# Graph attention over 400,000 edges: the weighting takes its exponentials from PSUM

## The diff under test

ScalarE takes the exponentials of a step twice. The first, new one goes to the first 32 columns of the PSUM bank that held the step's gathered q, and the weighting on VectorE reads it from there; it needs no wait for the segment sum of two steps ago. The second goes to `wgt` as before, for TensorE alone, under a semaphore of its own. TensorE gathers the q of two steps on into the same bank once the weighting is done, where before it waited for the clip.

```diff
--- before.py
+++ after.py
@@ -156,6 +156,7 @@
         decoded = sem("decoded")
         acc_zero = sem("acc_zero")
         ring_ready, near_ready, oh_ready, t_ready, ohT_ready = (sem(n) for n in ("ring_ready", "distance_ready", "onehot_ready", "transposed", "onehotT_ready"))
+        cols_ready = sem("weights_in_sbuf")
         q_ready, seg_ready, exp_ready = sem("q_gathered"), sem("seg_summed"), sem("exp_ready")
         att_done, w_done, acc_done = sem("att_clipped"), sem("weighted"), sem("accumulated")
         gathered = [sem(f"kv_gathered_{n}") for n in range(4)]
@@ -322,6 +323,10 @@
 
         SUM_BANK = bank(7)
 
+        def exp_bank(j):
+
+            return bank(2 + j % 2)[:, 0:G * H]
+
         CLAMPED = "each packed block is the minimum of itself and NB - 1, taken on the chip"
 
         def has(q):
@@ -621,10 +626,11 @@
 
             def exps(q, j, first2):
                 act.wait_ge(att_done, q + 1)
+                act.activation(exp_bank(j), att[:, j % 2, :], ACT.Exp).then_inc(exp_ready, 1)
                 if not first2:
                     act.wait_ge(seg_ready, q - 1)
                 a = att[:, j % 2, :].rearrange("p (g h) -> p g h", g=G)
-                act.activation(wgt[:, j % 2, :, D:WD], a, ACT.Exp).then_inc(exp_ready, 1)
+                act.activation(wgt[:, j % 2, :, D:WD], a, ACT.Exp).then_inc(cols_ready, 1)
 
             def move_T(q, j, first2):
                 act.wait_ge(t_ready, q + 1)
@@ -788,14 +794,14 @@
                 at = places(packed, D)
                 pe.wait_ge(ohT_ready, q + 1)
                 if not first2:
-                    pe.wait_ge(att_done, q - 1)
+                    pe.wait_ge(w_done, q - 1)
                 for t in range(G):
                     ins = pe.matmul(bank(2 + j % 2)[:, t * D:(t + 1) * D], onehotT[:, j % 2, t * P:(t + 1) * P],
                                     q_nodes[:, bass.ds(at[t], D)], start=True, stop=True)
                 ins.then_inc(q_ready, 1)
 
             def segment_sum(q, j, first2):
-                pe.wait_ge(exp_ready, q + 1)
+                pe.wait_ge(cols_ready, q + 1)
                 pe.wait_ge(w_done, q + 1)
                 if not first2:
                     pe.wait_ge(acc_done, (q - 1) * G)
@@ -1072,7 +1078,7 @@
                 dve.wait_ge(exp_ready, q + 1)
                 w = wgt[:, j % 2, :, 0:D].rearrange("p g (h e) -> p g h e", h=H)
                 v = kv[:, j % 4, :, D:KV].rearrange("p g (h e) -> p g h e", h=H)
-                e = wgt[:, j % 2, :, D:WD].unsqueeze(3).to_broadcast([P, G, H, HD])
+                e = exp_bank(j).rearrange("p (g h) -> p g h", g=G).unsqueeze(3).to_broadcast([P, G, H, HD])
                 dve.tensor_tensor(w, v, e, ALU.mult).then_inc(w_done, 1)
 
             def accumulate(q, j, t, at, first):
```

## The program it belongs to

```python
q = (x[src] @ qTrans).reshape(e, 8, 16)
k = (x[dst] @ kTrans).reshape(e, 8, 16)
v = (x[dst] @ vTrans).reshape(e, 8, 16)
expAtt = exp(clip(einsum('ehd,ehd->eh', q, k), -10, 10))
attNorm = segment_sum(expAtt, src)[src]
res = segment_sum(expAtt / (attNorm + 1e-8) * v, src) + x
out = layernorm(x + layernorm(res) * ln_scale + ln_bias)
# x: 12500 x 128 float32; src, dst: 400000 edges
```

## The kernel as it stood

| what | before |
|---|---|
| median of three runs | 4798.28 us (4793.31 to 4799.53) |
| profiled execution: its own time / its span | 4792.04 us / 4790.3 us |
| granted TensorE clock, share of full | 0.81 |
| busy: VectorE / GpSimd / TensorE / ScalarE | 75% / 70% / 62% / 61% |
| gathers issued by GpSimd | 3320, mean 977 ns |
| weighting, L1076, and products, L1060 | 830 each, mean 686 ns |
| exponentials, L627 | 830, mean 229 ns |
| chain that ended last, by engine | DVE 26%, DMA 24%, POOL 20%, issue 17% |

### Its profile

One profiled execution on the slowest core, in us unless ns is written; L12 is line 12 of the kernel. 1 busy time (PEld: TensorE's weight loads), 2 busy tenths in 40 slices (PEclk: granted clock), 3 DMA queues, 4 the chain that ended last, 5 costly groups with the idle time before them and its releaser, 6 DMA issues.

```text
span 4790.3 us, 89585 instructions
## 1 busy us (share of the span) xinstructions
PE 2971.6 (62%) x17447; PEld 2651.1 (55%) x17448; DVE 3580.3 (75%) x8750; ACT 2916.8 (61%) x8562; POOL 3356.8 (70%) x3388
## 2 busy tenths in 40 slices
PE   1276666666666666666666666666666666666640
PEld 1245555556656566556566666666566666656640
DVE  9977888888888888887666666666666666666678
ACT  8757777777555555555555555555555555555545
POOL 0006777777777777777777777777777777777766
PEclk7588889888888878888888888888888888887875
DMA  1043333333333333333333333333333333333323
GB/s 37 16 124 100 101 101 101 102 101 101 102 101 102 100 99 100 102 100 100 101 105 105 105 105 105 105 105 105 105 105 105 105 105 105 105 104 105 105 85 90
DMA packets 213197, 473.44 MB, mean 99 GB/s; under 512 B 55546, under 2 KB 106230, under 8 KB 212982
## 3 DMA queue, kind: packets, MB, share of 16 engines
q0 software_dynamic: 159360, 435.37, 31.5%
q1 hardware_dynamic: 53622, 35.58, 2.5%
HBM read 451.49 MB, written 19.25 MB: 98 GB/s over the span
## 4 chain that ended last, share of the span: by engine, by line
DVE 26%; DMA 24%; POOL 20%; issue 17%; PE 5%; DVEq 4%; ACT 4%; POOLq 1%; SPq 0%; ACTq 0%
DMA kv<-kv_rows,ring_idx 23%; POOL kv L489 20%; DVE prod L1060 7%; DVE att L1064 7%; DVE acc L1084 3%; DVEq L333 2%; DVE keys L894 2%; DVE wgt L1076 2%; DVE keys L895 2%; DVEq L340 1%; PE psum L805 1%; DVE att L1069 1%; ACT keys L677 1%; PE psum L793 1%; ACT ring_loc L605 1%
## 5 line engine op out<-in xcount | busy, mean ns | idle before, releaser
L489 POOL DMA_INDIRECT kv<-kv_rows,ring_idx x3320 | 3244.5, 977 | 1165.8 <-issue 841.7
L783 PE MATMUL psum<-ident,onehot 128*128 128x128 f32 x3320 | 645.2, 326 | 1213.8 <-ACT onehot L620 1211.5
L1084 DVE TENSOR_TENSOR acc<-acc,psum 128x136 f32 x3320 | 981.3, 296 | 513.3 <-issue 266.0
L805 PE MATMUL psum<-wgt,onehot 128*128 128x136 f32 x6640 | 1239.5, 344 | 173.6 <-DVE acc L1084 154.0
L805 PEld LDWEIGHTS psum<-wgt,onehot 128*128 128x128 f32 x6640 | 1114.2, 245 | 236.8 <-DVE acc L1084 155.9
L793 PE MATMUL psum<-q_nodes,onehotT 128*128 x6640 | 1147.1, 328 | 57.9 <-ACT onehotT L633 36.0
L783 PEld LDWEIGHTS psum<-ident,onehot 128*128 128x128 f32 x3320 | 423.4, 162 | 1368.3 <-ACT onehot L620 1358.3
L793 PEld LDWEIGHTS psum<-q_nodes,onehotT 128*128 128x128 f32 x6640 | 1047.7, 239 | 106.6 <-issue 94.1
L614 ACT ACTIVATE distance<-iota,ring_loc 128x128 bf16<-128x128 bf16 x3320 | 1054.3, 388 | 2.7 <-DVE keys L1048 2.6
L1060 DVE TENSOR_TENSOR prod<-kv,psum 128x512 f32<-128x512 f32 x830 | 569.7, 686 | 543.9 <-DMA kv<-kv_rows,ring_idx 498.4
L633 ACT ACTIVATE onehotT<-psum 128x512 f32<-128x512 f32 x830 | 493.4, 594 | 628.2 <-PE psum L783 625.4
(11 more groups left out here) (110 smaller groups left out, 1190.4 us busy)
## 6 DMA issues: line engine op xcount, KB each, us to landing
kv<-kv_rows,ring_idx POOLq DMA_INDIRECT x3320
kv_rows<-wgt SPq DMA_DIRECT2D x98, 128.0 KB, 1.7
kv<-in_x SPq DMA_DIRECT2D x26, 448.0 KB, 4.5
out<-keys SPq DMA_DIRECT2D x13, 448.0 KB, 3.2
src_later<-in_src SPq DMA_DIRECT2D x1, 859.0 KB, 8.3
keys<-in_dst SPq DMA_DIRECT2D x1, 859.0 KB, 7.9
kv<-in_x SPq DMA_DIRECT2D x2, 384.0 KB, 3.6
acc<-in_src SPq DMA_DIRECT2D x1, 703.5 KB, 4.4
```

The lines of the kernel that those rows point to most:

```text
L489: pool.indirect_dma_start(kv[:, j, t, :], None, kv_dram, bass.IndirectOffsetOnAxis(ap=ring_idx[:, j, t:t + 1], axis=0)).then_inc(gathered[ ...
L783: ins = pe.transpose(T_BANK[:, t * P:(t + 1) * P], onehot[:, j % 4, t * P:(t + 1) * P], ident[:, :])
L805: ins = pe.matmul(seg(q, j, t), onehot[:, j % 4, t * P:(t + 1) * P], wgt[:, j % 2, t, :], start=True, stop=True)
L1084: dve.tensor_tensor(a, a, seg(q, j, t), ALU.add).then_inc(acc_done, 1)
```

## A guess before measuring

The prediction took GpSimd's issue of the gathers to bound both parts of the edge loop. From 4798 us it took off 18 us for issues no longer stretched by the weighting, giving 4780 us, range 4748 to 4806.

## On the chip

The kernel now needs 0.8% less time.

The changed kernel takes 4759.35 us (median of four runs, 4754.87 to 4763.06) where the kernel before takes 4798.71 us in the same comparison, also four runs: a ratio of 0.992, 95% interval 0.9903 to 0.9937. The gain is 39 us, under 1% and clear of the noise. The two profiled executions took 4792.04 us and 4760.69 us.

The account below looks back on a forecast made before the run.

Parts of the forecast that it names:

- GpSimd's issue of gathers bounds both parts of the loop: Whole edge loop: GpSimd's gather issues set the time, 4.99 us per step of four later, 5.26 us while the sort runs.
- The extra ScalarE exponential: ScalarE, each step: about 0.23 us added (190 us in all), fitting into idle time; worth nothing, at most a few us.
- Issues were said to be stretched by operations with two SBUF operands: First 376 steps: sort's exchange and weighting on VectorE stretch GpSimd issues, some 100 us; the weighting's third is 30 us.
- somewhat over half: Weighting in the first 376 steps: of the 30 us that one PSUM operand might save, 18 us were taken.
- The later part: Steps after the sort: the weighting as it is stretches no issue there; the reason for taking only part of 30 us.
- The rival on the other side: Ring copies held up by the extra exponential, 0.05 us in each of 376 steps, stretching stays: 4817 us; slower 0.14.

## Review

### Why the prediction was right, and too small

The main cause of the measured gain: GpSimd's 3320 indirect gathers are issued without a pause other than a fixed 0.30 us, from the first to the last, and bound the edge loop. An issue that starts while VectorE runs an operation with both operands in SBUF is held up. The change moves one operand of the weighting to PSUM; in the first 376 steps the issues that start under the weighting, 183 before and 176 after, then lose 0.6 us in place of 36.1 us, and the whole profiled execution is 31.4 us shorter. With the weighting reading from SBUF again and waiting for the exponential there, and the second exponential and all else kept, the kernel took 4797.38 us, that of before 4797.29 us.

The measured 4759.35 us lies inside the forecast's 4748 to 4806 us; the range was wide enough to hold a term that was half as large as it should have been. Step by step:

- The forecast said that GpSimd's issue of gathers bounds both parts of the loop, the first 376 steps with the sort behind them and the 454 later ones. Right, and more strictly than said: no gap between two issues is above 0.32 us. A span that one engine's back-to-back instructions fill is moved only by what changes their length.
- The extra ScalarE exponential was to cost nothing, or a few us. Right: no cost shows. The kernel with it but without the PSUM operand stands at a ratio of 0.9998 (0.9988 to 1.0007).
- Issues were said to be stretched by operations with two SBUF operands, the weighting being a third of them. Right in kind and in size. 0.07 us per issue over the 1504 issues of the first part was put at about 100 us; counted, it is 108.9 us, of which 36.1 us, 33%, lie under the weighting. The sort's exchanges had 51.8 us before and 60.6 after, its other operations 17.6 and 16.4; in sum the issues lost 28.0 us of excess, and the steps took 28.1 us less.
- Of this third, 30 us, "somewhat over half" was taken, 18 us, since in the later part the weighting as it is stretches nothing. This is the step that failed, by the size of the term. The excess under the weighting fell by 35.5 us; with 8.8 us more under the sort's exchanges and smaller shifts, the gain was 31.4 us between the profiles and 39 us between the medians (30 to 47 by the interval). The later part was read as evidence against the mechanism, and was only a matter of timing. There a step is exactly four issues long, VectorE waits for the gathered rows, and the weighting falls at the same place of an issue again and again: 443 of 453 weightings start within 0.5 us after an issue's start and so end before the next. Moved 0.7 us later by an unused reduction ahead of it, the same weighting met 415 starts, cost 49.4 us of issue time, and the kernel took 4840.14 us. In the first part the sort's pieces shift the weighting against the issues. It met 183 starts; meetings at random would give some 196 (an estimate: 0.686 us of weighting in 1.32 us from issue to issue, 376 times).
- Between the 31.4 us of the profiles and the 39 us of the medians lies the luck of single executions. The profiled execution of the kernel before, 4792.04 us, was a quick one. Against that of the kernel with the operand back in SBUF, 4798.21 us, the changed kernel's is 37.5 us shorter; 34 us of them lie in the first 376 steps, and the excess of the issues there is 34 us smaller too (114.5 and 80.9 us).
- The rival on the other side was that the ring copies (ScalarE's copies of the row numbers for the gathers) end 225 of GpSimd's waits and would now come later. It did not come, and the row that it rested on was misread. A total of 68.5 us over 225 times with a longest of 0.3 us is the fixed gap, put down to whichever semaphore came last.

What the operand's place alone does was measured without the rest of the change: one more multiplication of 128x512 per step from step 376 on left those steps at 2269.4 us (2268.3 without it) when one operand was in PSUM, and made them 2317.4 us when both were in SBUF.

The Trainium skill, page "SBUF — State Buffer", section "Who interferes with whom", says that a VectorE instruction with two SBUF inputs contends with a GpSimd instruction that reads SBUF, and that one with at most one SBUF input outside the two-port modes doesn't. The traces agree on both halves, 197 ns for each issue under the old weighting and 3 ns under the new, if an indirect gather counts as a reader of SBUF: its row numbers, `ring_idx`, lie there. The same section says of `tensor_tensor` that a probe showed it not stalling DMA; for these indirect gathers the measurement differs and decides.

TensorE's granted clock was 0.810 of full in the profiled execution before and 0.835 in that after, but it doesn't account for the gain. The kernel with the weighting back on SBUF was granted 0.827 and took 4798 us in its profiled execution, the one with the added multiplication in PSUM 0.816 and 4765 us; of the changed kernel's own runs, one at 0.813 took 4758.01 us and one at 0.834 took 4763.06 us.

What stays open: how far the 60.6 us under the sort's exchanges and the 16.4 us under its other operations could be taken away as well, and whether it is the reading of the row numbers that is held; no run changed either.

### What to carry to other kernels

Look first whether the gaps of the busiest queue are all the same; then only the length of its instructions counts, and a mean that is longer in one stage (1.012 us against 0.943) is the thing to explain, by what runs beside the long ones. Where GpSimd issues indirect gathers, giving one operand of VectorE's two-operand operations a place in PSUM is worth a try if a bank is at hand; an additional 32-column exponential to get it there was free here. That a stage shows no contention may be its timing alone: an unrelated 0.7 us ahead of such an operation cost 43 us here.

### What the runs showed of the hardware

- An issue is held by what is in flight when it starts. Where more than 0.2 us of the two-SBUF-operand operation were left, the issue was longer by what was left less 0.12 us (median; 237 cases of the moved weighting, 242 of the added multiplication, from step 376 on, four in five of them within 3 ns of that). In the kernel before, the 18 issues of the first part that started at most 14 ns behind the weighting's start were not held (at most 7 ns too much); the 9 that started 45 to 75 ns behind it were, by 0.49 to 0.52 us.
- A weighting with two SBUF operands that starts behind the issue's start does nothing to it: in the kernel before, 161 weightings from step 376 on that were running 0.15 us into an issue, without having met its start, left it at 0.945 us.
- VectorE isn't held in turn: the weighting took 684 to 687 ns on average in the kernels where it reads SBUF twice and 681 ns with the PSUM operand, and it was not longer where it met 415 issues than where it met 7 (682 and 687 ns from step 376 on). A reduction with one SBUF operand, or an operation with one SBUF and one PSUM operand, left issues alone (3 to 4 ns).
